# Attention scores from two fp32r parts in alternating 64-row tiles of the array

### What is the reference?

```python
# x: (16, 128, 256), mask: (16, 256) of 0/1, 8 heads of 16 dimensions
def attention(x, mask, Wq, Wo):                 # B, D, T = 16, 128, 256
    q = transpose(x, (0, 2, 1)) @ Wq.T
    qh = q.reshape(B, T, 8, 16).transpose(0, 2, 1, 3)
    scores = 16 ** -0.5 * einsum('bhqd,bhkd->bhqk', qh, qh)
    cmask, rmask = mask[:, None, None, :], mask[:, None, :, None]
    logits = (scores * cmask + (1.0 - cmask) * -1e30) * rmask
    ctx = einsum('bhqk,bhkd->bhqd', softmax(logits), qh)
    return transpose(ctx.transpose(0, 2, 1, 3).reshape(B, T, D) @ Wo.T, (0, 2, 1))

def ffn(y, up_weight, down_weight, up_scale, down_scale, output_scale):
    hidden = relu(einsum('bsd,hd->bsh', y, sign(up_weight)) * up_scale)     # 1024 hidden
    return einsum('bsh,dh->bsd', hidden, sign(down_weight)) * down_scale * output_scale

def reference(...):
    return x + ffn(attention(x, mask, Wq, Wo), ...)
```

### Which lines change?

The projected q is split into two fp32r parts (high and low) in place of three bf16 parts. Three products of parts stand below each other in 48 rows, and with the rows for mask and maximum the scores contract over 49 and 51 rows. Two batches now share one buffer of 128 rows: even batches in rows 0 to 63, odd ones in rows 64 to 127. The matmuls of a head are issued in the order exponential, maximum, exponential, maximum, after the waits for both; before it was two of one and then two of the other. Edge rows, maxima rows and the stored parts are four bytes wide where they were two. VectorE makes the low part in one operation. A bf16 copy of the mask is stored for the load that broadcasts it.

```diff
-STACK_LOADS = 5
+STACK_LOADS = 3
+STORES = 3
...
-MID, HI, LO = 0, 1, 2
-
-AT_MID, AT_HI, AT_LO, AT_LAST_HI, STORED = 0, 2, 5, 6, 7
+HI, LO = 0, 1
+
+AT_HI, AT_LO, AT_LAST_HI, STORED = 0, 2, 3, 4
...
-EDGE = 6 * DK
+EDGE = 3 * DK
+TILE_ROWS = P // 2
 K_MASKED = EDGE + 1
 K_ALL = K_MASKED + 2
...
-    edges = nc.dram_tensor("edges_dram", (B + 2, 2, T), BF16, kind="Internal").ap()
-    parts = nc.dram_tensor("parts_dram", (B + 1, STORED * DK, NH * T), BF16, kind="Internal").ap()
+    edges = nc.dram_tensor("edges_dram", (B + 2, 2, T), F32, kind="Internal").ap()
+    masks_bf = nc.dram_tensor("masks_dram", (B + 2, T), BF16, kind="Internal").ap()
+    parts = nc.dram_tensor("parts_dram", (B + 1, STORED * DK, NH * T), F32, kind="Internal").ap()
...
-        q_parts = [sb(f"q_parts{i}", [P, 3, T], BF16) for i in range(2)]
-        q_rest = sb("q_rest", [P, T])
-        stack = [sb(f"stack{i}", [P, 2, NH, T], BF16) for i in range(RING)]
+        q_parts = [sb(f"q_parts{i}", [P, 2, T], F32R) for i in range(2)]
+
+        pair_stack = [sb(f"pair_stack{i}", [P, 2, NH, T], F32R) for i in range(RING // 2)]
...
-        neg_max_rows = [sb(f"neg_max_rows{i}", [2 * HALF * TT, P], BF16) for i in range(2)]
+        neg_max_rows = [sb(f"neg_max_rows{i}", [2 * HALF * TT, P], F32R) for i in range(2)]
...
+        def stack(r, start, stop):
+
+            return pair_stack[r // 2][r % 2 * TILE_ROWS + start:r % 2 * TILE_ROWS + stop, :, :, :]
 
...
-                    part = q_parts[i][:, n:n + 1, :].broadcast_to([P, times, T])
+                    part = q_parts[i][:, n:n + 1, :].bitcast(F32).broadcast_to([P, times, T])
                     sp.dma_start(to, part).then_inc(parts_stored[i], 16)
 
                 sp.wait_ge(q_hi_done, b + 1)
-                sp.wait_ge(q_mid_done, b + 1)
-                store(MID, AT_MID, 2)
-                store(HI, AT_HI, 3)
+                store(HI, AT_HI, 2)
                 store(HI, AT_LAST_HI, 1)
...
-                sp.dma_start(stack[r][EDGE:K_MASKED, :, :, :], row).then_inc(stack_loaded[r], 16)
+                sp.dma_start(stack(r, EDGE, K_MASKED).bitcast(F32), row).then_inc(stack_loaded[r], 16)
 
             def load_stack(b, r):
 
-                done = stack_loaded[r]
-                sp.dma_start(stack[r][0:EDGE, KEY, :, :], parts[b, 0:EDGE, :]).then_inc(done, 16)
-                for at, first in ((0, AT_HI - 1), (2 * DK, AT_HI - 1), (4 * DK, AT_LO)):
-                    sp.dma_start(stack[r][at:at + 2 * DK, QUERY, :, :],
-                                 parts[b, first * DK:(first + 2) * DK, :]).then_inc(done, 16)
+                for side, first in ((KEY, AT_HI), (QUERY, AT_HI + 1)):
+                    sp.dma_start(stack(r, 0, EDGE)[:, side, :, :].bitcast(F32),
+                                 parts[b, first * DK:first * DK + EDGE, :]).then_inc(stack_loaded[r], 16)
 
             def load_maxima(b, r, half):
 
                 sp.wait_ge(max_copied, b * 2 + (half + 1))
-                sp.dma_start(stack[r][K_MASKED:K_ALL, QUERY, half * HALF:(half + 1) * HALF, :],
-                             neg_max_rows[half][:, :]).then_inc(max_loaded[half], 16)
+                sp.dma_start(stack(r, K_MASKED, K_ALL)[:, QUERY, half * HALF:(half + 1) * HALF, :].bitcast(F32),
+                             neg_max_rows[half][:, :].bitcast(F32)).then_inc(max_loaded[half], 16)
 
...
-            def score_max(b, r, uses, h):
+            def max_operands(b, r, uses, h):
 
                 if h == 0:
                     pe.wait_ge(stack_loaded[r], (uses + 1) * (16 * STACK_LOADS))
                 if not (isinstance(b, int) and b == 0 and h < 2):
                     pe.wait_ge(maxed, b * NH + (h - 1))
-                for t in range(TT):
-                    mm = nc.tensor.matmul(ps_max[h % 2][:, t * T:(t + 1) * T],
-                                          stack[r][0:K_MASKED, QUERY, h, t * P:(t + 1) * P],
-                                          stack[r][0:K_MASKED, KEY, h, :], start=True, stop=True)
-                mm.then_inc(max_scored, 1)
-
-            def score_exp(b, r, h):
+
+            def score_max(r, h, t):
+                rows = stack(r, 0, K_MASKED)
+                return nc.tensor.matmul(ps_max[h % 2][:, t * T:(t + 1) * T],
+                                        rows[:, QUERY, h, t * P:(t + 1) * P],
+                                        rows[:, KEY, h, :], start=True, stop=True)
+
+            def exp_operands(b, h):
 
                 if h % HALF == 0:
                     pe.wait_ge(max_loaded[h // HALF], b * 16 + 16)
                 if not (isinstance(b, int) and b == 0 and h < 2):
                     pe.wait_ge(exp_done, b * NH + (h - 1))
-                for t in range(TT):
-                    mm = nc.tensor.matmul(ps_exp[h % 2][:, t * T:(t + 1) * T],
-                                          stack[r][0:K_ALL, KEY, h, t * P:(t + 1) * P],
-                                          stack[r][0:K_ALL, QUERY, h, :], start=True, stop=True)
-                mm.then_inc(exp_scored, 1)
+
+            def score_exp(r, h, t):
+                rows = stack(r, 0, K_ALL)
+                return nc.tensor.matmul(ps_exp[h % 2][:, t * T:(t + 1) * T],
+                                        rows[:, KEY, h, t * P:(t + 1) * P],
+                                        rows[:, QUERY, h, :], start=True, stop=True)
 
...
-                    score_exp(b, r, h)
+                    exp_operands(b, h)
                     if ahead1:
-                        score_max(b1, r1, uses1, h)
+                        max_operands(b1, r1, uses1, h)
+
+                    for t in range(TT):
+                        exp_score = score_exp(r, h, t)
+                        if ahead1:
+                            max_score = score_max(r1, h, t)
+                    exp_score.then_inc(exp_scored, 1)
+                    if ahead1:
+                        max_score.then_inc(max_scored, 1)
...
-                        pe.wait_ge(q_rest_done, b3)
+                        pe.wait_ge(q_lo_done, b3)
...
-                nc.scalar.copy(q_parts[i][:, 1, :], bank[:, 0:T]).then_inc(q_hi_done, 1)
+                    act.wait_ge(parts_stored[i], stores * (STORES * 16))
+                nc.scalar.copy(q_parts[i][:, HI, :], bank[:, 0:T]).then_inc(q_hi_done, 1)
 
...
-            def split_projection(b, i, stages=(0, 1, 2), bank=ps_up):
-
-                if 0 in stages:
-                    if not (isinstance(b, int) and b == 0):
-
-                        dve.wait_ge(q_lo_done, b)
-                    dve.wait_ge(q_hi_done, b + 1)
-                    nc.vector.tensor_tensor(q_rest[:, :], bank[:, 0:T], q_parts[i][:, 1, :],
-                                            ALU.subtract).then_inc(q_rest_done, 1)
-                if 1 in stages:
-                    dve.wait_ge(q_rest_done, b + 1)
-                    nc.vector.tensor_copy(q_parts[i][:, 0, :], q_rest[:, :]).then_inc(q_mid_done, 1)
-                if 2 in stages:
-                    dve.wait_ge(q_mid_done, b + 1)
-                    nc.vector.tensor_tensor(q_parts[i][:, 2, :], q_rest[:, :], q_parts[i][:, 0, :],
-                                            ALU.subtract).then_inc(q_lo_done, 1)
+            def split_projection(b, i, bank=ps_up):
+                dve.wait_ge(q_hi_done, b + 1)
+                nc.vector.tensor_tensor(q_parts[i][:, LO, :], bank[:, 0:T], q_parts[i][:, HI, :],
+                                        ALU.subtract).then_inc(q_lo_done, 1)
 
...
+                for rows in pair_stack:
+
+                    nc.vector.memset(rows[:, KEY, :, :].bitcast(F32), 1.0).then_inc(constants_set, 1)
+                dve.wait_ge(rows_zeroed, 3)
...
-                        split_projection(b3, r3 % 2, (0,))
+                        split_projection(b3, r3 % 2)
```

More of the change, by code:

```diff
@@ L23 @@
 NEG = -1e30 / SCALE
-TWO_ONES = float(np.array([0x3F803F80], np.uint32).view(np.float32)[0])
 BLOCKS = 2 * T // 32
@@ L102, in attention_ffn @@
         mask16 = sb("mask16", [B, T])
-        r16 = sb("r16", [B + 2, T], BF16)
-        neg16 = sb("neg16", [B + 2, T], BF16)
+        mask16_bf = sb("mask16_bf", [B + 2, T], BF16)
+        r16 = sb("r16", [B + 2, T], F32R)
+        neg16 = sb("neg16", [B + 2, T], F32R)
         x_masked = [sb(f"x_masked{i}", [P, T]) for i in range(2)]
         x_copy = [sb(f"x_copy{i}", [P, T]) for i in range(2)]
-        q_parts = [sb(f"q_parts{i}", [P, 3, T], BF16) for i in range(2)]
-        q_rest = sb("q_rest", [P, T])
-        stack = [sb(f"stack{i}", [P, 2, NH, T], BF16) for i in range(RING)]
+        q_parts = [sb(f"q_parts{i}", [P, 2, T], F32R) for i in range(2)]
+        pair_stack = [sb(f"pair_stack{i}", [P, 2, NH, T], F32R) for i in range(RING // 2)]
         v_ones = [sb(f"v_ones{i}", [P, TT, NH, 32]) for i in range(RING)]
@@ L159, in attention_ffn @@
         scale_made = sem("scale_made")
-        q_rest_done, q_mid_done, q_lo_done = sem("q_rest_done"), sem("q_mid_done"), sem("q_lo_done")
+        q_lo_done = sem("q_lo_done")
```

(40 more changed lines are left out.)

### What did one profiled run look like?

One profiled execution on the slowest core, in us unless ns is written; L12 is line 12 of the kernel. 1 busy time (PEld: TensorE's weight loads), 2 busy tenths in 40 slices (PEclk: granted clock), 3 DMA queues, 4 the chain that ended last, 5 costly groups with the idle time before them and its releaser, 6 DMA issues.

```text
span 233.8 us, 5527 instructions
## 1 busy us (share of the span) xinstructions
PE 196.9 (84%) x1734; PEld 148.3 (63%) x1734; DVE 168.7 (72%) x354; ACT 137.9 (59%) x311; POOL 71.8 (31%) x86
## 2 busy tenths in 40 slices
PE   0621898957699999999799979997999799999884
PEld 0500254634478877887588758875887588777774
DVE  7721865886637798779877987798779977843572
ACT  2200155946559478946794679476856785688050
POOL 4240001000344047405540474036412741245050
PEclk9999999988979999999999999999999999999999
DMA  5669564698715254526252535254525452010011
GB/s 140 208 170 219 133 185 125 192 301 250 188 39 140 79 140 126 142 80 181 79 137 79 147 114 137 79 137 123 137 79 137 123 137 79 1 48 0 3 45 46
DMA packets 28500, 28.66 MB, mean 123 GB/s; under 512 B 3410, under 2 KB 24582, under 8 KB 28486
## 3 DMA queue, kind: packets, MB, share of 16 engines
q1 hardware_dynamic: 27926, 26.66, 43.1%
q0 software_dynamic: 560, 1.84, 2.2%
HBM read 18.44 MB, written 9.91 MB: 121 GB/s over the span
## 4 chain that ended last, share of the span: by engine, by line
PE 59%; DVE 16%; DMA 10%; SPq 6%; issue 4%; ACT 4%; ACTq 0%; DVEq 0%
PE ps_ctx L450 12%; PE ps_down L476 11%; PE ps_exp L431 10%; PE ps_max L419 9%; DMA stack<-parts_dram 5%; DVE maxima L703 5%; PE ps_up L466 4%; PE ps_down L466 3%; DVE q_parts L695 3%; PE ps_up L399 2%; PE ps_turn L408 2%; SPq L203 2%; PE ps_turn L458 2%; DMA down_raw<-in_down_t 2%; DMA parts_dram<-q_parts 2%
## 5 line engine op out<-in xcount | busy, mean ns | idle before, releaser
L703 DVE TENSOR_REDUCE maxima<-ps_max 128x2 f32<-128x512 f32 x128 | 85.8, 682 | 37.0 <-PE ps_max L419 35.7
L613 ACT ACTIVATE probs<-ps_exp 128x512 f32<-128x512 f32 x128 | 75.6, 600 | 35.8 <-PE ps_exp L431 32.7
L419 PE MATMUL ps_max<-stack 97*128 97x256 bf16 x256 | 52.7, 290 | 11.5 <-DMA stack<-parts_dram 8.0
L431 PE MATMUL ps_exp<-stack 99*128 99x256 bf16 x256 | 52.0, 286 | 7.0 <-DMA stack<-neg_max_rows 4.4
L353 POOL TENSOR_TENSOR hid_lo<-hidden,hid_hi 128x512 fp32r<-128x512 f32 x29 | 37.0, 1277 | 37.3 <-ACT hid_hi L628 36.9
L419 PEld LDWEIGHTS ps_max<-stack 97*128 97x128 bf16 x256 | 25.0, 103 | 20.6 <-issue 9.8
L450 PE MATMUL ps_ctx<-probs,v_ones 128*32 128x256 f32 x512 | 36.6, 405 | 0.0
L431 PEld LDWEIGHTS ps_exp<-stack 99*128 99x128 bf16 x256 | 17.7, 100 | 24.0 <-issue 16.8
L476 PE MATMUL ps_down<-down_sign,hid_hi 128*128 128x256 f32 x112 | 30.9, 307 | 0.0
L476 PE MATMUL ps_down<-down_sign,hid_lo 128*128 128x256 f32 x112 | 28.1, 282 | 0.0
L360 POOL TENSOR_TENSOR out_all<-out_all,x_all (+1 forms) x7 | 8.9, 1271 | 59.1 <-DVE out_all L753 59.1
(11 more groups left out here) (70 smaller groups left out, 292.9 us busy)
## 6 DMA issues: line engine op xcount, KB each, us to landing
stack<-parts_dram SPq DMA_DIRECT2D x16, 384.0 KB
stack<-parts_dram SPq DMA_DIRECT2D x48, 128.0 KB
parts_dram<-q_parts SPq DMA_DIRECT2D x17, 192.0 KB, 2.1
parts_dram<-q_parts SPq DMA_DIRECT2D x17, 128.0 KB, 1.9
parts_dram<-q_parts SPq DMA_DIRECT2D x34, 64.0 KB, 1.8
out<-out_all POOLq DMA_DIRECT2D x7, 256.0 KB, 2.6
up_raw<-in_up_t SPq DMA_DIRECT2D x2, 512.0 KB, 3.4
down_raw<-in_down_t SPq DMA_DIRECT2D x2, 512.0 KB, 4.0
```

Source lines behind the costliest of these rows:

```text
L419: mm = nc.tensor.matmul(ps_max[h % 2][:, t * T:(t + 1) * T], stack[r][0:K_MASKED, QUERY, h, t * P:(t + 1) * P], stack[r][0:K_MASKED, KEY, ...
L431: mm = nc.tensor.matmul(ps_exp[h % 2][:, t * T:(t + 1) * T], stack[r][0:K_ALL, KEY, h, t * P:(t + 1) * P], stack[r][0:K_ALL, QUERY, h, :], ...
L613: nc.scalar.activation(probs[:, h, :], ps_exp[h % 2][:, :], ACT.Exp, scale=SCALE).then_inc(exp_done, 1)
L703: nc.vector.reduce_max(maxima[:, h // HALF, h % HALF, :], ps_max[h % 2][:, :].rearrange("p (t k) -> p t k", t=TT), AX_X).then_inc(maxed, 1)
```

### How fast was the old version?

| what | before |
|---|---|
| time, median of 3 | 232.5 us (232.35 to 233.17) |
| profiled execution, its own time | 235.46 us |
| span in the trace | 233.8 us |
| TensorE matmuls busy | 196.9 us (84%) |
| VectorE busy | 168.7 us (72%) |
| ScalarE busy | 137.9 us (59%) |
| GpSimd busy | 71.8 us (31%) |
| moved by DMA | 28.66 MB |
| chain that ended last, TensorE | 59% of the span |
| chain that ended last, VectorE | 16% |
| chain that ended last, DMA | 10% |

### What happened to the run time?

Change in run time: +6.1%.

The change made the kernel slower. It takes 247.12 us (median of 4, 246.47 to 247.77); the kernel before takes 232.83 us beside it (232.35 to 233.57). The ratio is 1.061, with a 95% interval of 1.0568 to 1.0653.

The account below looks back on a forecast made before the run. TensorE was taken to bound the steady part. A gain of 0.8 us a slot over about 14 slots gave 11 us and the head about 1 us; 232.5 - 12 made about 220.5 us, with a range of 212 to 230.

Parts of the forecast that it names:

- a gain of 0.8 us a slot on the path that sets the end: Slots: what surfaces of TensorE's and VectorE's savings, 0.8 us a slot, 11 us over about 14 slots.
- a shorter start: Head of the kernel: two VectorE operations and one store fewer before the first scores, about 1 us.
- nothing for the transfers: DMA: moves about the same bytes, so no time was added or taken off.
- TensorE's gain: Score matmuls: pairs run side by side, up to 1.8 us a slot, counted as 0.9 to 1.5 for weight loads.
- VectorE's relief: VectorE in each slot: loses two operations of about 0.42 us each, 0.85 us a slot.
- The way to the other side: Score matmuls don't overlap, weight loads show, joined waits delay the context: 0.3 us a slot lost, 236 us; slower had 0.11.

Follow-up runs that it names:

- the sequences: Six matmul sequences, four score-like matmuls then eight full-array fp32r ones, each repeated eight times, added behind the changed kernel's own work; the kernel took 319.75 us.

### Why was the prediction wrong?

Forecast were 220.5 us, and 247.12 came, against 232.83 before. The sum counted a gain of 0.8 us a slot on the path that sets the end, a shorter start, and nothing for the transfers. A slot is the work on one of the 16 batches, numbered from 0.

**The step that failed most: the transfers were counted by bytes, and as free.** Nothing was added for them because DMA moves about the same bytes. A slot's loads of the score operands are indeed 786 KB before and after. But they went to 96 partitions, 32 of them in the upper half, and now go to 48 that all lie in one half of the 128. They land 6.93 us after their issue in place of 5.47. This is the main cause. With bf16 parts in the same tiles, half the bytes, the kernel took 219.65 us. With all transfers as in the change and only TensorE reading the operands as bf16 it took 243.48 us, so the larger transfers make some 24 us between these two. Where the bytes go was tested by itself in the bf16 kernel with its loads made twice, the bytes of the change: it took 237.95 us when the second went to the same 48 rows, and 226.56 us when it went to 48 rows of the other half, 11.4 us less at equal bytes and instructions. The size of the pieces is a smaller part: with rows loaded in pieces of 4096 bytes and not 8192 the changed kernel took 243.41 us, and the loads landed after 6.65 us.

In the middle of the kernel the transfers are one of two limits that lie close together. The loads are issued about 4.8 us after a slot begins and are needed when the next begins, so with 4.8 and 6.93 us a slot can't be much shorter than 12 us; the even ones were 10.80. Each slot from 3 to 14 began 0.1 to 0.7 us after the landing of its loads or of the maxima rows that queued behind them. But in slots 6 to 13 TensorE waited for them only 2.6 us in all; its own steps had grown too, as told below. By an estimate from these steps, fp32r on TensorE adds 0.8 us a slot to the bf16 kernel's 219.65 us, up to 232 us if loads never held a slot. So of the 27.5 us between that kernel and the changed one at least 15 are the transfers', and by the same estimate the change without them would have come out between a clear gain and none.

The Trainium skill bears on this in "SBUF — State Buffer", section "Door 1: The DMA port swizzle": partitions 0 to 63 reach only 8 of the 16 ports by which DMA writes. The runs agree in direction. The same page says, in the section "Can I just issue two DMAs to hit both halves?", that two transfers to the two halves serialize, and were measured at only 6% over a single one. Here the loads with the second one in the other half landed after 5.77 us and not 6.66, and the measurement decides.

**The start was forecast 1 us shorter, and slot 3 began 7.3 us later** (70.9 us against 63.6), 7.3 of the 11.0 us between the two traces. The two operations of VectorE and the store did go. But the first slots have no feed-forward work to hide loads behind, and weights are loaded at the same time. The first stack loads stand in the chain of waits with 6.9 us where they had 4.9. With half the bytes slot 3 began at 57.5 us, with the second load to the same rows at 66.8, and with it in the other half at 62.5. The rest of the start's loss, between 66.8 and 70.9 us, was not taken apart cleanly. With TensorE reading bf16 the changed kernel's slot 3 began at 69.5 us, so most of this rest goes with the transfers that are still larger there (stores of twice the bytes, rows of 8192 bytes). The stretches at half clock, 10.2 us in the changed kernel's start against 3.4 before, are in it too.

**TensorE's gain was taken for 0.9 to 1.5 us a slot, and it is a loss of 0.6.** The forecast was that two score matmuls run side by side in the two halves of the array. They do, within 0.01 us. But a visit to the tiles with only two pairs costs more than it saves: four scores between eight full-array fp32r matmuls took 1.43 us a round in the full array and 1.58 in the two tiles. The matmul that enters, the one that leaves and the one behind it follow after 0.20 to 0.22 us in place of 0.12, and with fp32r the second pair too follows after 0.22. Pairs beyond these take 0.12 each. In the kernel most heads stand between other matmuls. Slots 6 to 13 of the changed kernel took 96.8 us where the kernel before with one operation of VectorE took 89.0: of the 7.7 us, 2.6 are TensorE's waits for loads and 5.1 are its longer steps, 0.64 us a slot. With bf16 parts, tiles against the full array gained 0.15 us a slot, and the steps between score matmuls added up to 8.2 us in these slots where fp32r has 14.5. The type cost 3.6 us of the whole (243.48 us with TensorE reading the same data as bf16); in the middle all that this saved came back as waiting for loads. The Trainium skill, in "TensorEngine Tiling (Array Packing)", section "Key Properties", says that a change of the tiling mode drains TensorE; the 0.20 to 0.21 us on both sides of each visit agree with that.

**VectorE's relief came at the size forecast, in part by luck.** It was forecast at 0.85 us a slot, two operations of about 0.42 us, from the row of the one operation that stays; the two that go take 0.28 and 0.43 us when nothing lies beside them. Leaving the two operations out of the kernel before brought 7.5 us (227.05 against 234.50), and slots 6 to 13 fell from 95.7 to 89.0 us, 0.84 a slot. The mean was right and the reason was not: even slots gained nothing and odd ones 1.67 us, since there the cast took 1.1 to 2.0 us beside GpSimd's work in place of 0.28. This gain hides in the result. Slots 6 to 13 of the changed kernel are only 1.0 us longer than before, but 7.7 us longer than with this relief alone.

**The way to the other side was named, with half of its reason.** It said that the matmuls in the two halves don't overlap, that each costs a weight load that is no longer hidden, and that the joined waits hold exponentials back, at 0.3 us a slot and 236 us. They do overlap, and the loss on TensorE is twice that, by the steps around the tiles. In the bf16 kernel on the full array with joined waits, slots took 10.82 and 11.52 us, within 0.06 us of those of the kernel before with one operation of VectorE (10.80 and 11.46), so the joined waits cost next to nothing. That the transfers could be the limit was not considered, although in the kernel before the loads landed only 0.5 to 2.2 us ahead of most slots of the middle.

The tail has a loss of its own: from slot 15 to the last matmul 26.3 us against 24.6. With bf16 it was 25.5 us in tiles and 24.6 in the full array, so 0.9 us is the tiles' and 0.8 the type's.

Open is by what the landing grows with the place: the runs show that 48 partitions in one half take the bytes more slowly than 96 in both, not whether the half or the number counts, nor where the bytes queue. That full-array fp32r scores would have been quicker in the kernel itself was not tried; the sequences alone speak for it. Nor was an earlier issue of the loads. In the middle of the changed kernel the stores that they read from had landed 2.5 to 4.5 us before SyncE issued them, behind the second half of the maxima rows.

### What carries over to other kernels?

Before a layout is changed, ask of each load when it is issued, when it lands and when it is needed; a slack of 1 us disappears when equal bytes go to fewer partitions, and to one half of them. Row tiles pay when several pairs follow each other: count the visits, not only the matmuls, and put 0.3 us on each, 0.4 with fp32r, against 0.12 us that each pair saves (estimates from the sequences). When the transfers set the period, what TensorE or VectorE saves turns into waiting, and when two limits lie close together, neither alone brings the gain; so look at what the start of each round waits for before adding gains up.

### What did the hardware show that was not expected?

- 786 KB for one slot landed after 5.8 us when the loads were split over both halves of the partitions (96 rows), and after 6.7 us in one half (the same 48 rows twice), with 4096-byte packets at 15.3 and 12.7 GB/s each.
- fp32r operands cost 0.02 us over bf16 for four matmuls in the full array, and 0.10 us in two-tile operation, where the second pair followed after 0.22 us in place of 0.12.
- After a visit to the row tiles not only the first full-array matmul was late (0.20 us) but the second as well (0.22 us in place of 0.12).
- A VectorE cast of 128x256 float32 to bf16 from SBUF to SBUF took 0.28 us alone and up to 2.04 us beside GpSimd's operations, while the maxima from PSUM stayed between 0.65 and 0.69 us. The Trainium skill, "SBUF — State Buffer", section "Who interferes with whom", says that VectorE and GpSimd lock a shared pair of ports against each other; the trace agrees, with the cast ending some 0.2 us after the end of a GpSimd operation each time.
